# Reordering a slot pair of a fused graph-convolution and attention kernel on TensorE and VectorE

## The edit

Within a pair, TensorE now does its transposes, then the context product, the output product and the transposed reciprocals, then the scores, then the jobs; before, the scores came first. VectorE does everything that belongs to older slots, and the first layer norm, in front of the pair's masks. The exponentials move one slot later, the output product three, the second residual four. GpSimd's residual moves to slots 8 to 11, and the stores are placed anew in the DMA queue.

```diff
-EXP_LAG, TRANSPOSE_LAG = 1, 4
+EXP_LAG, TRANSPOSE_LAG = 2, 4
-RINV_LAG, PV_LAG, CTX_LAG, WO_LAG, Y2_LAG, STATS2_LAG, NORM2_LAG = 7, 9, 9, 10, 11, 12, 15
+RINV_LAG, PV_LAG, CTX_LAG, WO_LAG, Y2_LAG, STATS2_LAG, NORM2_LAG = 7, 9, 11, 13, 15, 15, 17
-RESIDUAL_SLOTS, X_WITH_BIAS_SLOTS = (8, 10, 12, 14), (20, 21, 22, 24)
+RESIDUAL_SLOTS, X_WITH_BIAS_SLOTS = (8, 9, 10, 11), (20, 21, 22, 24)
...
                     stack_group(b - 1, 1, "q")
+                    store((b, -1), 0)
+                    load_mask(b - 1, NT - 1)
                     store((b, -1), 1)
-                    load_mask(b - 1, NT - 1)
-                    store((b, -1), 2)
                 load_adj(b)
                 if load_mask_of_previous:
                     copy_v(b - 1, 1)
+                    store((b, -1), 2)
                     store((b, -1), 3)
...
                 load_x(b)
-                store((b, 0), 0)
                 copy_v(b, 0)
...
-                if (n := due(graph, NT, max(step - NT, 0))) is not None:
+
+                if (n := due(graph, NT, max(step - NT - 1, 0) if step else -1)) is not None:
                     pe.wait_ge(y2_ready, n)
...
+                    turn(b, first)
+                    turn(b, second)
+                    context(b, second)
+                    out_product(b, second)
+                    turn_reciprocals(b, second)
                     scores(b, first)
                     scores(b, second)
-                    out_product(b, first)
-                    context(b, second)
-                    turn(b, first)
-                    turn(b, second)
-                    turn_reciprocals(b, second)
                     for j, part in PLAN.get(r, []):
                         job(graph, j, part)
...
+                    copy_reciprocals(b, second)
+                    residual2(b, second)
+                    normalise_context(b, second)
+                    moments2(b, second)
+                    copy_turned(b, first)
+                    variance2(b, second)
                     if normalising:
                         normalise1(graph, 0)
+                        normalise1(graph, 1)
+                    normalise2(b, second)
                     mask_scores(b, first)
                     mask_scores(b, second)
-                    if normalising:
-                        normalise1(graph, 1)
                     reciprocals(b, second)
                     widen_reciprocals(b, second)
-                    copy_turned(b, first)
-                    moments2(b, first)
-                    variance2(b, first)
-                    copy_reciprocals(b, second)
-                    normalise_context(b, second)
-                    residual2(b, second)
-                    normalise2(b, second)
...
-                    rstd_2(b, 2 * p)
+                    rstd_2(b, 2 * p + 1)
```

## The computation

```python
def gcn(x, adj, W, b): return adj @ (x @ W) + b
h = relu(gcn(x, adj, W1, b1)); h = relu(gcn(h, adj, W2, b2))
x = layernorm(x + gcn(h, adj, W3, b3))
q, k, v = heads(x @ Wq.T + bq), heads(x @ Wk.T + bk), heads(x @ Wv.T + bv)
scores = (q @ k.T) * 32 ** -0.5 * (adj + adj)
ctx = softmax(scores) @ v
x = layernorm(x + merge(ctx) @ Wo.T + bo)
```

## Where the time went without the edit

| what | value |
|---|---|
| median of 3 executions | 1288.02 us (1287.06 to 1288.63) |
| the profiled execution's own time, and its span | 1291.98 us, 1290.2 us |
| mean granted TensorE clock, share of full speed | 0.977 |
| busy: PE, DVE, ACT, POOL | 1196.6 us (93%), 938.0 us (73%), 784.6 us (61%), 331.5 us (26%) |
| granted clock, 570.0 to 581.5 us and 584.2 to 588.4 us | 1.00 and 0.66 |
| chain that ended last, largest shares | PE 74%, DVE 10%, issue 5%, ACT 4%, POOL 3%, DMA 3% |

### Its profile

One profiled execution on the slowest core, in us unless ns is written; L12 is line 12 of the kernel. 1 busy time (PEld: TensorE's weight loads), 2 busy tenths in 40 slices (PEclk: granted clock), 3 DMA queues, 4 the chain that ended last, 5 costly groups with the idle time before them and its releaser, 6 DMA issues.

```text
span 1290.2 us, 30353 instructions
## 1 busy us (share of the span) xinstructions
PE 1196.6 (93%) x10706; PEld 1014.4 (79%) x10706; DVE 938.0 (73%) x2607; ACT 784.6 (61%) x1764; POOL 331.5 (26%) x906
## 2 busy tenths in 40 slices
PE   6779999999999998999989999899999999899886
PEld 5667887888788787887878788787887878788764
DVE  3547777777777687777777777777778768777776
ACT  3146666656576566666666566666657656565675
POOL 3203223131322313123131321323132231322121
PEclk9889999989999999999999999999999999999999
DMA  5191855819367391945829276490936729174570
GB/s 175 21 154 56 139 100 77 166 28 148 77 113 134 51 152 53 143 96 86 157 39 148 66 126 121 64 168 27 151 86 107 140 45 153 59 119 71 76 122 18
DMA packets 91589, 130.02 MB, mean 101 GB/s; under 512 B 7336, under 2 KB 42288, under 8 KB 91440
## 3 DMA queue, kind: packets, MB, share of 16 engines
q1 hardware_dynamic: 91440, 128.09, 56.9%
HBM read 44.18 MB, written 8.39 MB: 41 GB/s over the span
## 4 chain that ended last, share of the span: by engine, by line
PE 74%; DVE 10%; issue 5%; ACT 4%; POOL 3%; DMA 3%; SPq 1%; DVEq 0%; ACTq 0%; POOLq 0%
PE job L381 38%; PE turn L504 15%; PE ctx_ps L528 9%; PE score L488 6%; PE ctx_ps L553 3%; DVE masked L707 3%; DVE hids_l L830 2%; ACT probs L605 2%; PE job L460 1%; ACT probsT L591 1%; DVE hids_h L828 1%; DMA q_stack<-q_l 1%; DMA mask<-in_adj 1%; ACT hid L620 1%; POOL rstd L976 1%
## 5 line engine op out<-in xcount | busy, mean ns | idle before, releaser
L605 ACT ACTIVATE probs<-masked,shift 128x512 f32<-128x512 f32 x512 | 368.0, 719 | 245.9 <-POOL shift L943 217.7
L707 DVE CUSTOM_DVE_ANT_0 masked<-score,mask 128x512 f32<-128x512 f32 x512 | 331.4, 685 | 30.3 <-PE score L488 30.1
L591 ACT ACTIVATE probsT<-turn 128x512 f32<-128x512 f32 x384 | 225.0, 586 | 157.8 <-PE turn L504 157.4
L943 POOL TENSOR_SCALAR shift<-rowmax 128x1 f32<-128x1 f32 x512 | 109.8, 216 | 789.4 <-DVE rowmax L707 788.1
L504 PE MATMUL turn<-ident,probs 128*128 128x128 f32 x2048 | 282.2, 281 | 3.3 <-ACT probsT L591 3.2
L504 PEld LDWEIGHTS turn<-ident,probs 128*128 128x128 f32 x2048 | 233.7, 143 | 46.8 <-issue 27.2
L488 PE MATMUL score<-k_stack,q_stack 128*128 128x512 f32 x512 | 174.6, 418 | 44.7 <-DVE rowmax L707 38.3
L528 PEld LDWEIGHTS ctx_ps<-probsT,v_use 128*32 128x32 f32 x4096 | 105.3, 110 | 63.5 <-ACT probsT L591 32.6
L528 PE MATMUL ctx_ps<-probsT,v_use 128*32 128x128 f32 x4096 | 139.4, 277 | 13.9 <-ACT probsT L591 10.4
L488 PEld LDWEIGHTS score<-k_stack,q_stack 128*128 128x128 f32 x512 | 91.0, 196 | 64.1 <-DVE rowmax L707 49.3
L849 DVE TENSOR_TENSOR prod_l<-job,prod_h 128x512 fp32r<-128x512 f32 x96 | 65.1, 688 | 50.5 <-ACT prod_h L630 48.7
(11 more groups left out here) (102 smaller groups left out, 2418.5 us busy)
## 6 DMA issues: line engine op xcount, KB each, us to landing
adj_in<-in_adj SPq DMA_DIRECT2D x16, 1024.0 KB, 6.0
mask<-in_adj SPq DMA_DIRECT2D x64, 256.0 KB, 10.3
k_stack<-k_h SPq DMA_DIRECT2D x64, 256.0 KB, 5.6
k_stack<-k_l SPq DMA_DIRECT2D x64, 256.0 KB, 8.3
q_stack<-q_h SPq DMA_DIRECT2D x64, 256.0 KB, 12.2
q_stack<-q_l SPq DMA_DIRECT2D x64, 256.0 KB, 12.7
x_in<-in_x SPq DMA_DIRECT2D x16, 512.0 KB, 9.2
v_use<-v_new SPq DMA_DIRECT2D x32, 256.0 KB, 5.4
```

Source lines behind the costliest of these rows:

```text
L591: act.activation(probsT[:, step % 2, h, :], turn_ps[k % 2][:], ACT.Copy).then_inc(copied_act, 1)
L605: act.activation(probs[:, k % 4, :], masked[:, k % MASKED, :], ACT.Exp, bias=shift[:, h:h + 1], scale=SCORE_SCALE, accum_out=rowsum[:, ste ...
L707: dve.tensor_tensor_reduce(masked[:, i % MASKED, :], score_ps[i % 2][:], mask[:, t, :], 1.0, float(np.finfo(np.float32).min), ALU.mult, AL ...
L943: pool.tensor_scalar(shift[:, h:h + 1], rowmax[:, h:h + 1], -SCORE_SCALE, None, ALU.mult).then_inc(shift_ready, 1)
```

## Timing with the edit

New time over old: 0.9701, so faster.

The changed kernel takes 1250.08 us (median of 4 executions, 1248.57 to 1251.08) against 1288.33 us for the kernel before, measured beside it. The ratio is 0.9701, with a 95% interval of 0.9688 to 0.9714: 38 us, or 3.0%, faster.

A forecast was written before the change was run, and what follows sets the result against it. The prediction took TensorE to bound the kernel, busy for 93% of the span. Savings of 19 us idle, 23 us clock and 5 us short waits, less 4 us in the last graph, gave 43 us: 1245 us, range 1222 to 1272.

The forecast's parts named there:

- The bound and the wait: TensorE, busy 93% of the span, bounds; its scores wait 38.3 us for masks behind a layer norm awaiting GpSimd's last residual.
- The idle time left: At the scores' wait for masks, once per graph: 1.2 us of idle left of 2.4, saving 19 us over 16 graphs.
- The clock: After the scores' wait: a shorter gap may leave TensorE's clock up, returning 1.4 us per graph, 23 us in all.
- The short waits: On TensorE: context products behind the transposes lose their short waits for copies, about 5 us.
- The last graph: Without jobs, it drains one pair longer; nearly full VectorE waits for GpSimd's root ahead of its masks, costing some 4 us.
- The way to the other side: Second layer norm's root delays TensorE 1 us per output tile, 64 tiles: 1309 us; slower by over 0.2% given 0.07.
- the credit given to the new order as a whole: On TensorE: two transposes, about 1 us, now between two pairs' scores, counted towards cutting the idle from 2.4 to 1.2 us.

## Afterwards

### Why the prediction came out right, and which of its terms were off

The main cause of the gain is one line: GpSimd's residual moved from slots 8, 10, 12 and 14 to slots 8 to 11. With that line alone the kernel before went from 1289.6 to 1243.1 us, a ratio of 0.9634; with everything but that line the changed kernel took 1293.5 us, 1.0020 of the kernel before. The change as a whole took 1250.1 us. The prediction said 1245 us, 1222 to 1272.

- **The bound and the wait.** The prediction said that TensorE sets the time and that its largest wait, once per graph, comes from VectorE's masks standing behind a layer norm that stands behind GpSimd's last residual. Shown: with the residual left late, VectorE waits 38.5 us for it in 15 graphs, as in the kernel before; with it early that wait is gone, in either order. The mechanism is a queue: GpSimd computed the root, then split a tile of x, then the residual, and VectorE needed the last of these to start. A residual tile took 0.74 us on GpSimd; an addition of the same shape on VectorE, one input in PSUM, took 0.41 us. The Trainium skill, "GPSIMD Engine Reference", section 4.1, says that two-input elementwise work is about twice as slow on GpSimd as on VectorE; the 0.74 against 0.41 us agrees roughly, at 1.8.
- **The idle time left, sized nearly right, one of its reasons wrong.** The prediction expected 1.2 us of idle to remain per graph and 19 us to be saved; 0.91 us remained and the wait fell from 38.3 to 16.5 us, by 21.8 us. But it counted the two transposes, now between the scores of two pairs, as part of the saving. They are not: with the residual late and the transposes there, the scores still waited 2.51 us per graph. All four tiles of the layer norm now stand ahead of the masks, where two stood before, and that uses up what the transposes give. Putting the second half back behind the masks took the time to 1239.4 us, 10.7 us below the change as made.
- **The clock, right in kind and more than twice too large.** The prediction took the slow stretch of one graph, 1.4 us, for all 16, 23 us. Behind the 16 waits of the kernel before, the granted clock was down 11 times and at 1.00 five times. And a slow stretch cost less than it seemed: nine graphs that began with one took 77.4 us on average from wait to wait, four that did not took 76.3 us (a fifth ended in a shorter wait), so the nine cost about 9 us. The clock that was withheld, span times one less its mean, fell by more, from 29.7 to 11.2 us; but TensorE stood idle 0.42 us less in a graph with a slow stretch, so part of it cost no time. That a wait of 0.9 us leaves the clock up was right: 1.00 around it. The Trainium skill, "TensorE: Matmul & The Clock Gate", section "Part 1: The HAM clock gate", describes two levels, the lower of which is the resting state and the upper one released by activity; the slow stretches behind 11 of the 16 waits before and the 1.00 behind the waits of 0.91 us agree with that, and the 1.00 behind the other five shows that the length of a wait alone does not decide.
- **The short waits, sized too small.** The prediction gave 5 us for context products that would no longer wait for copies, a figure that it took from no row. Four kinds of waits of the transposes, the context and the output product came to 10.4 + 3.5 + 3.2 + 2.6 = 19.7 us before and 7.7 + 2.6 + 1.0 + 0.9 = 12.2 us after. Ahead of the last graph they fell from 8.4 us to none. All that is left of them lies in the last graph, 11.3 us before and 12.2 us after; most of it is now transposes that wait for VectorE's copies.
- **The last graph, sized nearly right, its reason not borne out.** The prediction charged 4 us for it, since VectorE, nearly full there, would wait for GpSimd's root ahead of its masks. From the scores behind the last wait in the steady part to the end it took 1290.2 - 1198.1 = 92.1 us before and 1249.3 - 1154.4 = 94.9 us after, 2.8 us more. But VectorE was busy for only 65.3 of the last 92.2 us before. An output step takes 6.62 us where VectorE does not wait for the root and 6.63 where it waits 0.91 us, against 5.94 before; after that wait VectorE stands another 0.69 us until scores come. Two other things are in the trace. The transposes wait 1.2 to 1.4 us in each such step for VectorE's copy of the transposed probabilities, which now stands behind the second residual and its moments. And VectorE waits 5.3 us for a store to land, 3.0 us before; with the masks behind it the scores wait 3.3 us, 1.8 before, and the chain that ended last runs through that store. Neither was tried by itself, so which of them costs the 2.8 us stays open.
- **The way to the other side.** That this root might delay TensorE at all 64 output tiles did not happen: VectorE waited for it at 21 of them only, and where jobs fill the pairs TensorE shows no wait that follows from it.

Two steps failed: the size of the clock term, and the credit given to the new order as a whole. Without the early residual the order brings nothing in the whole, and with both halves of the first layer norm ahead of the masks the whole change is slower than the moved residual alone (0.9701 against 0.9634 of the kernel before, intervals apart). Most of that lies in the last graph: the profiled spans differ by 8.2 us, 6.1 of them behind the last graph's transposes of `xn` (93.9 against 87.8 us), while a graph in the middle took 74.08 us after the change and 73.93 with the moved residual alone. With one half behind the masks the change is ahead (1239.4 against 1243.1 us, ratios 0.9603 and 0.9634, intervals just apart; 73.3 us per graph), as it then keeps the order's shorter waits for copies. The moved residual paid for both.

That the forecast came so near is in part luck. Ahead of the last graph the wait for the masks gave 23 us (forecast 19), the clock about 9 (forecast 23) and the waits for copies 8.4 (forecast 5); the last graph took 2.8 back (forecast 4). This makes about 38 us of the 40.9 us between the profiled spans, where the forecast had 43: a clock term some 14 us too large stood beside two terms some 7 us too small together.

### What to carry to other kernels

When an engine waits for a small result, follow the chain to the instruction that ended last in the slow engine's queue; moving that one piece of side work a few slots earlier may be worth more than a new order of the busy engine. Price each line of a bundled change on its own: here one line was worth 46 us, while the rest beside it lost 7 us as made and gained 4 us with one step of it put back. Work placed ahead of an instruction that the bounding engine needs must be ready by then, or the gain is given back at that place.

### What the runs showed of the hardware

Not every wait of the same length lowered TensorE's clock: behind four successive waits of 2.47 to 2.48 us the granted clock was 0.66 and 0.64 in two stretches and 1.00 in the two that lay between them, and over the whole kernel before it was down behind 11 of 16 waits. From the first of these four on, seven graphs of the kernel before took 77.3 and 76.3 us by turns, the longer ones where the clock was down at their start, while after the change, with waits of 0.91 us and no slow stretch in between, they took 74.08 us each. Behind the wait of 3.26 us in the last graph it was down again, 0.61 over the next 6.2 us. Before the change, a slow stretch held TensorE 1.44 us longer at its work, yet made the graph only 1.02 us longer.
